# Turning the maxima's parts with a TensorE matmul instead of VectorE's transposition

### What does this kernel compute?

```python
q = q * cos + rotate_half(q) * sin
k = k * cos + rotate_half(k) * sin
scores = jnp.einsum('bhqd,bhkd->bhqk', q, k) / np.sqrt(HD).astype(np.float32)
attn = jax.nn.softmax(scores, axis=-1)
out = jnp.einsum('bhqk,bhkd->bhqd', attn, v)
```

### What does the change do?

The transposition on VectorE is gone. A matmul with the parts (128 x 24) as weights and the identity as moving data puts 24 rows of 128 into a PSUM bank; ScalarE copies them to `mrow`; one DMA for each head spreads 12 of the rows over three rows of `QT`, where there were four for each head. The PSUM bank is the next of the three that the exponentials use, so their numbering shifts by one with each group (the last group uses a bank of the maxima). The matmul stands ahead of the exponential tile that is ten tiles before the group's first, and for group 0 behind a unit of maxima. One later block of the output projection moves by two tiles.

```diff
-CUT_AT = 3
-ROW_DMAS = 4
+ROW_DMAS = 1
+TURN_FIRST = 28
+ROWS_BEFORE = [0] + [2 * A_STEP * g - 10 for g in range(1, NG)]
-LATE = {(NG - 2, 19): ("O", 0), (NG - 2, 23): ("O", 1), (NG - 2, 31): ("O", 2),
+LATE = {(NG - 2, 19): ("O", 0), (NG - 2, 25): ("O", 1), (NG - 2, 31): ("O", 2),
...
-        mrow = sb("mrow", [P, 2, 32], BF16)
+        mrow = sb("mrow", [2 * 3 * CT, 2, P], BF16)
...
+        def row_slots(h, g):
+
+            j, c = g % PAIRS, g // PAIRS
+            return (QT[HR * h + R_QK:HR * h + R_ALL, j, c * CS:(c + 1) * CS], mrow[3 * CT * h:3 * CT * (h + 1), g % 2, :])
+
+        def row_bank(g):
+
+            return EXP[(ROWS_BEFORE[g] + g) % C_EXP] if g < NG - 1 else A0 + 1
...
-                return EXP[n % C_EXP]
+                return EXP[exp_slot(n) % C_EXP]
...
             def rows(g):
 
-                j, c = g % PAIRS, g // PAIRS
-                sp.wait_ge(rows_ready, g + 1)
-                for a in range(4):
-                    sp.dma_start(row_slots(0, j, c, a), mrow[32 * a:32 * a + 3 * CT, g % 2, :])\
-                        .then_inc(m_in[0][j], 16)
+                sp.wait_ge(p_ready, rows_copied(g))
+                to, at = row_slots(0, g)
+                sp.dma_start(to, at).then_inc(m_in[0][g % PAIRS], 16)
...
-                v.transpose(mrow[:, i % 2, :], mp[:, i % 2, :]).then_inc(rows_ready, 1)
...
+            def take_rows(g):
+
+                act.wait_ge(rows_turned, g + 1)
+                if g >= 2:
+                    for h in range(2):
+                        act.wait_ge(m_in[h][(g - 2) % PAIRS], 16 * ((g - 2) // PAIRS + 1))
+                a.copy(mrow[:, g % 2, :], ps[0:2 * 3 * CT, row_bank(g), 0:P]).then_inc(p_ready, 1)
...
+                    if g * B_STEP + k in ROWS_BEFORE:
+                        take_rows(ROWS_BEFORE.index(g * B_STEP + k))
                     exp_tile(g, k)
...
+            def turn_rows(g):
+
+                pe.wait_ge(mp_ready, g + 1)
+                if g == NG - 1:
+                    pe.wait_ge(a_free, UNITS)
+                elif g:
+                    pe.wait_ge(p_ready, ROWS_BEFORE[g] + g + 1)
+                t.matmul(ps[0:2 * 3 * CT, row_bank(g), 0:P], mp[:, g % 2, 0:2 * 3 * CT], identb[:, :], start=True, stop=True)\
+                    .then_inc(rows_turned, 1)
...
+                    if n in ROWS_BEFORE[1:]:
+                        turn_rows(ROWS_BEFORE.index(n))
                     exp_mm(g, k)
```

More of the change, by code:

```diff
@@ L297, in macaron @@
         mp_ready = sem("mp_ready")
-        rows_ready = sem("rows_ready")
+        rows_turned = sem("rows_turned")
         o_out = [[sem(f"o_out{h}_{x}") for x in range(2)] for h in range(2)]
@@ L312, in macaron, with rows_until, exp_slot, exps_done @@
         block = ctx.enter_context(nc.Block())
-        def row_slots(h, j, c, a):
-            to = QT[HR * h + R_QK:HR * h + R_ALL, j, c * CS:(c + 1) * CS]
-            return to.rearrange("r (q a n) -> r q a n", q=CT, a=4)[:, :, a, :]
+        def row_slots(h, g):
[3 more added lines that the diff above has]
+            return EXP[(ROWS_BEFORE[g] + g) % C_EXP] if g < NG - 1 else A0 + 1
+        def rows_until(n):
+            return sum(at <= n for at in ROWS_BEFORE)
+        def exp_slot(n):
+            return n + min(rows_until(n), NG - 1)
+        def exps_done(n):
+            return n + 1 + rows_until(n) + C_EXP
+        def rows_copied(g):
+            return ROWS_BEFORE[g] + g + 1 + C_EXP
         def sum_rows(h, kind, half, g):
@@ L385, in exp_bank @@
             if n < WIDE_FROM:
-                return EXP[n % C_EXP]
+                return EXP[exp_slot(n) % C_EXP]
             i = (n - WIDE_FROM) % WIDE
-            return EXP[(WIDE_FROM + i) % C_EXP] if i < C_EXP else A0 + i - 1
+            return EXP[(exp_slot(WIDE_FROM) + i) % C_EXP] if i < C_EXP else A0 + i - 1
         def chunk(t, c):
@@ L634, in cut_max @@
                 if i >= 2:
-                    pool.wait_ge(rows_ready, i - 1)
+                    pool.wait_ge(rows_turned, i - 1)
                 step(g.tensor_tensor(parts[:, :, 0, :], zero, whole, ALU.subtract))
@@ L643, in rows @@
             def rows(i):
[L645 to L649, removed]
+                pool.wait_ge(p_ready, rows_copied(i))
+                to, at = row_slots(1, i)
+                g.dma_start(to, at).then_inc(m_in[1][i % PAIRS], 16)
             def sums(i):
@@ L994, in _ @@
                     whole_max(LAST_OF.index(n - TOP_AT))
-                if n - CUT_AT in LAST_OF:
-                    max_rows(LAST_OF.index(n - CUT_AT))
                 g, u = n // A_STEP, n % A_STEP
@@ L1000, in _ @@
             whole_max(NG - 1)
-            max_rows(NG - 1)
             def take(c):
@@ L1443, in exp_mm @@
                 if n >= WIDE_FROM + WIDE:
-                    pe.wait_ge(p_ready, n - WIDE + 1 + C_EXP)
+                    pe.wait_ge(p_ready, exps_done(n - WIDE))
                 elif n >= WIDE_FROM + C_EXP:
                     pe.wait_ge(a_free, UNITS)
-                elif n >= C_EXP:
-                    pe.wait_ge(p_ready, n + 1)
+                elif exp_slot(n) >= C_EXP:
+                    pe.wait_ge(p_ready, exp_slot(n) + 1)
                 t.matmul(ps[:, exp_bank(n), :], KT[rows, j, kt * P:(kt + 1) * P], QT[rows, j, c * CS:(c + 1) * CS],
                          start=True, stop=True).then_inc(b_ready, 1)
+            def turn_rows(g):
[6 more added lines that the diff above has]
+                    .then_inc(rows_turned, 1)
             def pv_tile(n):
@@ L1456, in pv_tile @@
                     pe.wait_ge(po_free, g + C_ONE)
-                pe.wait_ge(p_ready, 2 * (n + 1) + C_EXP)
+                pe.wait_ge(p_ready, exps_done(2 * n + 1))
                 if n == 0:
@@ L1474, in late @@
                         pe.wait_ge(a_free, UNITS)
+                        if c == 1:
+                            pe.wait_ge(p_ready, rows_copied(NG - 1))
                         if c >= 2:
@@ L1596, in _ @@
                 maximum(n)
+                if n == TURN_FIRST:
+                    turn_rows(0)
             warm(LAST_FILL, PO)
@@ L1622, in _ @@
             pv_tile(NG * NT - 1)
-            pe.wait_ge(p_ready, NG * B_STEP + C_EXP)
+            pe.wait_ge(p_ready, exps_done(NG * B_STEP - 1))
             late("F", 2)
```

### What does the profiler show before the change?

How to read it: one execution, slowest core, us unless ns; L and a number is a source line. 1 busy time by engine, 2 the same in 40 slices (tenths; PEclk the granted TensorE clock), 3 DMA queues, 4 the chain that set the end, 5 groups by cost and what they waited for, 6 DMA issues and landing times.

```text
span 728.6 us, 17601 instructions
## 1 busy us (share of the span) xinstructions
PE 704.1 (97%) x6830; PEld 237.3 (33%) x6834; DVE 687.4 (94%) x889; ACT 626.5 (86%) x1193; POOL 279.2 (38%) x559
## 2 busy tenths in 40 slices
PE   6899989999999999999999999999999999999996
PEld 4774322222222222222222222222222222224386
DVE  6789999999999999999999999999999999997576
ACT  4545429999999999999999999999999999999963
POOL 4546433454554552333222222232222222324331
PEclk9999999999999999999999999999999999999997
DMA  7003110000110110110000000000000000000002
GB/s 233 4 1 96 35 34 2 5 3 27 26 25 26 25 26 26 25 43 5 4 5 3 5 4 5 20 5 4 4 3 5 5 6 9 18 5 6 5 5 59
DMA packets 25264, 15.52 MB, mean 21 GB/s; under 512 B 14150, under 2 KB 23174, under 8 KB 24918
## 3 DMA queue, kind: packets, MB, share of 16 engines
q1 hardware_dynamic: 12684, 10.71, 5.3%
q0 software_dynamic: 10016, 3.02, 2.2%
q10 hardware_dynamic: 2480, 0.66, 0.4%
HBM read 9.41 MB, written 3.31 MB: 17 GB/s over the span
## 4 chain that ended last, share of the span: by engine, by line
PE 89%; DVE 7%; issue 1%; ACT 1%; DVEq 1%; DMA 1%; POOL 0%; SPq 0%; ACTq 0%
PE ps L1464 40%; PE ps L1449 25%; PE ps L1428 14%; DVE mh L945 3%; PE ps L1361 2%; PE ps L1302 2%; PE ps L1379 2%; PE ps L1314 1%; DVE ring L806 1%; DVE xn L734 1%; PE ps L1479 1%; PE ps L1400 1%; DMA X<-in_L_attn_x_dram 1%; PE ps L1369 0%; DVE X L873 0%
## 5 line engine op out<-in xcount | busy, mean ns | idle before, releaser
L945 DVE TENSOR_REDUCE mh<-ps 128x2 f32<-128x1024 f32 x512 | 586.0, 1215 | 4.8 <-PE ps L1428 4.4
L1242 ACT ACTIVATE ring<-ps 128x512 f32<-128x512 f32 x1024 | 547.6, 600 | 27.2 <-PE ps L1449 10.7
L1464 PE MATMUL ps<-ring,Vx 128*32 128x256 f32 x4096 | 324.5, 391 | 0.9 <-ACT outT L1250 0.9
L1449 PE MATMUL ps<-QT,KT 51*128 51x512 bf16 x1024 | 318.0, 382 | 0.5
L1428 PE MATMUL ps<-KT,QT 48*128 48x512 bf16 x1024 | 296.8, 383 | 1.2 <-DVE mh L945 0.6
L1464 PEld LDWEIGHTS ps<-ring,Vx 128*32 128x32 f32 x4096 | 81.9, 108 | 203.2 <-ACT ring L1242 174.8
L1449 PEld LDWEIGHTS ps<-QT,KT 51*128 51x128 bf16 x1024 | 70.4, 94 | 218.0 <-ACT ring L1242 201.8
L659 POOL DMA_DIRECT2D rope<-outT x80 | 43.1, 544 | 159.6 <-ACT outT L1250 151.4
L648 POOL DMA_DIRECT2D QT<-mrow x128 | 71.6, 564 | 43.3 <-DVE mrow L962 38.7
L636 POOL TENSOR_TENSOR mp<-zeros,top 128x8 bf16<-128x8 f32 x32 | 6.4, 200 | 157.5 <-DVE top L953 157.5
L1428 PEld LDWEIGHTS ps<-KT,QT 48*128 48x128 bf16 x1024 | 57.5, 93 | 15.6 <-issue 11.3
(11 more groups left out here) (147 smaller groups left out, 377.9 us busy)
## 6 DMA issues: line engine op xcount, KB each, us to landing
rope<-rope_tables SPq DMA_DIRECT2D x2, 1024.0 KB, 6.4
QT<-mrow SPq DMA_DIRECT2D x128, 0.8 KB
QT<-mrow POOLq DMA_DIRECT2D x128, 0.8 KB, 1.7
rope<-outT POOLq DMA_DIRECT2D x80, 8.0 KB, 1.6
rope<-outT SPq DMA_DIRECT2D x80, 8.0 KB
q_bounce<-XB SPq DMA_DIRECT2D x3, 384.0 KB, 2.4
QT<-q_bounce SPq DMA_DIRECT2D x18, 64.0 KB
QT<-q_bounce POOLq DMA_DIRECT2D x18, 64.0 KB, 3.3
```

The lines of the kernel that those rows point to most:

```text
L945: v.tensor_reduce(mh[:, g % 2, :, q, kb], ps[:, bank:bank + 2, :], AX.X, ALU.max)\
L1242: a.activation(ring[:, n % PRING, :], ps[:, exp_bank(n), :], ACT.Exp, scale=SCALE).then_inc(p_ready, 1)
L1449: t.matmul(ps[:, exp_bank(n), :], KT[rows, j, kt * P:(kt + 1) * P], QT[rows, j, c * CS:(c + 1) * CS], start=True, stop=True).then_inc(b_re ...
L1464: mm = t.matmul(ps[r:r + 32, PO, 0:QH], Vx[:, kt, col:col + 32], ring[:, (2 * n + h) % PRING, half * QH:(half + 1) * QH], start=(kt == 0), ...
```

### What were the times without the change?

| what | value |
|---|---|
| median of 3 runs | 728.95 us (727.27 to 730.42) |
| the profiled execution's own time | 730.37 us |
| its span | 728.6 us |
| TensorE (PE) busy | 704.1 us, 97% |
| VectorE (DVE) busy | 687.4 us, 94% |
| ScalarE (ACT) busy | 626.5 us, 86% |
| GpSimd (POOL) busy | 279.2 us, 38% |
| mean granted TensorE clock | 0.992 of full |

### What was expected?

The prediction took VectorE to bound the middle stretch by a little, with TensorE close behind. From 728.95 us it took 3.7 for removed transpositions and added 0.5 for stalls: 725.7 us, between 721.5 and 730.

### What happened to the run time?

Run time went up by 0.76%.

The kernel became slower: 734.86 us (734.29 to 736.28, 4 runs) against 728.54 us in four runs of the kernel before (727.27 to 730.42). The ratio with its 95% interval is 1.0076 (1.0059 to 1.0094); the two medians alone give 1.0087, and against the 729.2 us of 25 further runs of the kernel before it is 1.0078. 725.7 us had been forecast, and 730 was the top of the range.

The account below looks back on a forecast made before the run.

Parts of the forecast that it names:

- VectorE sets the pace of the middle stretch: Long middle stretch: VectorE is the bound by a little, about 18.2 us plus the transposition per group of 16 steps.
- 3.7 us for the transpositions taken out: VectorE's path in the middle stretch: 31 transpositions of 0.12 us each removed, a gain of 3.7 us.
- 0.4 us of slack per group: TensorE in the middle stretch: spare time of 0.4 us per group, enough to take the added matmul.
- the matmul costs 0.1: TensorE, once per group: the added 128-column matmul with its weight load takes 0.1 us or so, an estimate.
- The 17.8 us per group: TensorE's need per group of 16 steps in the middle stretch, from steps starting 1.11 us apart.
- The rotation of banks: Rows take one of three exponential banks, so one exponential per group waits longer; such stalls counted 0.5 us in all.
- The 0.5 us counted for stalls in all: Whole kernel: 0.5 us added for stalls not made up, from ScalarE's copy and the borrowed bank.
- the row DMAs, issued five steps ahead of the group, are in time: Row DMAs, cut from four to one per head, land in about 1.7 us and should arrive before the group.
- the sum: Whole kernel: 728.95 - 3.7 for transpositions + 0.5 for stalls = 725.7 us.
- The strongest way to the other side: Bank and copy stall TensorE 0.4 us per group beyond slack: 12 us, giving 737 us; slower by over 0.5%: chance 0.15.

### Why was the prediction wrong?

**The main cause of the measured outcome** is one late DMA. After the change GpSimd waits 7.47 us for ScalarE's copy of the rows of group 6 before it may go on, where it waited 1.26 us for VectorE's transposition. Behind that wait, in its program order, stand four output DMAs, the cutting of a later block of queries and the scatter of the next block. The scatter starts 3.3 us later (217.64 instead of 214.36 us), TensorE idles 2.93 us for it and then runs at a granted clock of 0.61 for 4 us: 4.55 us in all, once. With the row DMAs moved to the end of GpSimd's and SyncE's rounds, and all else as changed, the kernel took 729.24 us instead of 734.86; with only GpSimd's row DMAs of group 6 held back in the kernel before, it took 734.84. There the scatter started 5.0 us later and not 3.3, so that this experiment shows the mechanism, and the equal size is in part chance.

**That VectorE sets the pace of the middle stretch: right.** A second transposition, 0.09 us on VectorE, lengthened 29 groups (from ScalarE's first copy of a group's output to its 30th) by 2.6 us, which is 29 x 0.09.

**3.7 us for the transpositions taken out: half.** The price of one, 0.12 us, was read rightly, but the time is gained only as far as TensorE can follow. With the matmul in place, taking the transpositions away shortened 29 groups by 1.8 us. Part of the rest shows as idle time of VectorE behind each of the six steps in which TensorE gives it no unit of maxima: 0.47 us each before, 0.61 to 0.71 after.

**That TensorE has 0.4 us of slack per group, and the matmul costs 0.1: both off.** The 17.8 us per group were 16 ordinary steps of 1.11 us, read from two loads at 388.37 and 389.48 us. Those steps do not follow a step without a maximum, as was said: the nearest one is at 398.6 us. They follow the step of the group's output copy, which takes 1.31 us, in TensorE's weight loads before:

```profile
384.84 0.09 PEld L1449 LDWEIGHTS ps<-QT,KT 51*128 51x128 bf16 x1 [0.41 <-ACT ring L1242]
...
386.15 0.09 PEld L1449 LDWEIGHTS ps<-QT,KT 51*128 51x128 bf16 x1 [0.41 <-ACT ring L1242]
```

With one such step a group is 15 x 1.11 + 1.31 = 18.0 us, which leaves 18.2 - 18.0 = 0.2 us. And one turning costs TensorE 0.26 us, most of it in the step behind the matmul, whose second exponential tile comes late. The rotation of banks had been named as a risk; the slack had been counted too large. With 18.0 + 0.26 us TensorE is now at about 18.2 us per group, as VectorE is without its transposition, which is why there was less to gain. The 0.5 us counted for stalls in all was near: matmul, copy and borrowed bank, with the transposition still there, lengthened 29 groups by 0.4 us. The net of the change in the stretch, without the late DMA, is -1.4 us where -3.7 + 0.5 = -3.2 had been forecast.

**That the row DMAs, issued five steps ahead of the group, are in time: right, and the question was too narrow.** No exponential matmul waited for its rows in the middle stretch. What was not asked is what else waits in the queue that issues them. GpSimd was only 38% busy before; its order, not its load, was what counted. This is the step that failed: the sum has no term for work behind a lengthened wait, and that term, put at nothing, was 734.86 - 729.24 = 5.6 us.

**The strongest way to the other side** was forecast as 0.4 us in each of 31 groups, 737 us. The end did lie on that side and near that size, but by luck, as the mechanism was another: without the late DMA the kernel with matmul, copy and borrowed bank takes 729.24 us. The borrowed bank does delay one step in each group, by 0.21 us, but matmul, copy and bank together lengthened 29 groups by only 0.4 us, where 12 us had been named.

**What stays open.** The 1.4 us gained in the stretch (29 groups take 527.5 us with the row DMAs last, 528.9 before) are not in the end time: the kernel with the row DMAs issued last is at 1.0009 (0.9994 to 1.0024) of before. In the profiles, the span ends 2.9 us after the last output DMA is issued before, and 4.9 us after it with the row DMAs last; these are the last rows of both kernels, whose spans are 728.6 and 727.1 us:

```profile
725.70 0.40 ACTq L1272 DMA_DIRECT2D out_dram<-X  x1
```

```profile
722.16 0.40 ACTq L1289 DMA_DIRECT2D out_dram<-X  x1
```

All three kernels with the matmul have 4.8 to 4.95 us there, and the three without 2.5 to 2.9. What happens in these 2 us was not tried.

The end times of the kernel before are also less sharp than 1.4 us. Of its 25 runs, 8 had a mean granted clock of 0.996 or more and a median of 726.9 us, the other 17 one of 0.991 or 0.992 and a median of 729.8; the kernel with the row DMAs last was at 0.992 or 0.993 in all ten. What decides between the two clocks was not tried.

The late DMA cost 5.6 us of the end time, 1 us more than the 4.55 us seen at the wait. In the profiles the rest lies behind the stretch: from the 30th output copy to the issue of the last output DMA it is 727.71 - 660.05 = 67.7 us after, and 722.16 - 655.89 = 66.3 us with the row DMAs last. The granted clock there differs from one profile to the next (from 712 to 716 us it is 0.70 after, 0.81 before and 1.00 with the row DMAs last). Why it does, and whether the late DMA brings it about, is not shown: the kernel with one row DMA held back rose by 5.6 us too, 0.5 less than the 6.1 us of its wait.

The Trainium skill ("VectorE: DVE Perf Modes", Rules for kernel authors) calls VectorE's own transposition the fastest for 32 x 32 blocks within a bank. The rows here agree: for the same 24 columns VectorE loses 0.12 us to its transposition, against 0.26 us of TensorE and 0.24 us of ScalarE. For a whole 128 x 128 transposition the same section recommends TensorE, if the result may go to PSUM; no run here has one.

### What carries over to other kernels?

When a change makes an engine wait longer for something, read what stands behind that wait in the engine's program order, and when each of those results is needed; the engine's busy share says nothing about it. A DMA issued from such a queue should stand behind work that is already possible. And price what a relieved engine can give back against the next engine's whole period, with its irregular steps counted in, not against its best step.

### What did the runs show of the hardware?

A wait of 2.93 us on TensorE cost 4.55 us, since the granted clock behind it was 0.61 on average over 4 us before it was back at 0.96 and more; a wait of 4.24 us lengthened its group by 24.36 - 18.28 = 6.1 us (copies at 219.42 and 243.78 us with one row DMA held back). Two transpositions back to back took VectorE 0.13 + 0.09 us.

The Trainium skill ("Perfetto Trace Analysis", Per-engine timelines) calls ScalarE, VectorE and GpSimd strict first-in-first-out. GpSimd's rows agree: with everything that the scatter needs long at hand, it still came after the row's DMA. With the row DMAs issued last, the scatter started at 209.99 us instead of 217.64.
